# Scan: the softplus parts go through two PSUM banks, and dt*u moves from VectorE to GpSimd

### What does this kernel compute?

```python
ssm = jnp.einsum('btd,ed->bte', u, xproj_w)
dt_r, Bm, Cm = (ssm[..., :R], ssm[..., R:R + N], ssm[..., R + N:])
dt = jax.nn.softplus(jnp.einsum('btr,dr->btd', dt_r, dtproj_w) + dtproj_b)
dA  = jnp.exp(dt[..., None] * A)
dBu = (dt * u)[..., None] * Bm[:, :, None, :]
h = dA_t * h + dBu_t                    # for each token t
y = jnp.einsum('bdn,bn->bd', h, C_t)    # and y = y + u * Dp afterwards
```

### What was edited?

- The two halves of ScalarE's pieces are joined into single 734-column instructions (Abs, Exp, Square, Relu, Ln), so ACT_PIECE_AT has 9 entries where there were 13.
- Square and Ln write to `pre2`, which is PSUM banks 6 and 7, and a new ScalarE piece writes Relu(xdt) there. VectorE's three softplus pieces read it as one operand; the third is now a plain add.
- The product dt*u goes from VectorE to GpSimd (`step`), after state 12 of the slot before. The drives wait for it on `dtu_done`.
- Bank 6 is no longer a decay bank: there are three (banks 3 to 5) where there were four.
- The pieces stand at other places. TensorE's two matmuls for dt (banks 7 and 6) now follow ScalarE's copy of `ssm` alone and stand at n = 1; its first matmul waits for VectorE's pieces of the slot before. The gating is at j = 5, where it was at j = 4.

```diff
-PD = 4
+PD = 3
-GATE_AT = 4
-PE_PIECE_AT = (0, 3, 4)
-ACT_PIECE_AT = (3, 5, 6, 5, 6, 6, 7, 7, 8, 8, 9, 11, 11)
-DVE_PIECE_AT = (19, 24, 26, 28)
+GATE_AT, DTU_AT = 5, 12
+PE_PIECE_AT = (0, 1, 1)
+ACT_PIECE_AT = (3, 5, 5, 6, 6, 7, 7, 10, 12)
+DVE_PIECE_AT = (16, 20, 24)
...
+        pre2 = psum[:, 3072:4096].rearrange("p (h t) -> p h t", h=2)[:, :, 0:TC]
...
         def scan_pool(pool, l):
 
+            def step(S):
+                pool.wait_ge(pre_dve, PD * (S + 1))
+                at = (S % SLOTS) * UW
+                nc.gpsimd.tensor_tensor(dtu[S % 2], dt_[S % 2], U[:, at:at + UW],
+                                        ALU.mult).then_inc(dtu_done, 1)
+
+            pool.wait_ge(silu_done, 48 * (l + 1) + 4)
+            step(SLOTS * l)
...
                         if k == 0:
-                            pool.wait_ge(pre_dve, PD * S + 4)
+                            pool.wait_ge(dtu_done, S + 1)
...
+                    if n == DTU_AT and s + 1 < SLOTS:
+                        step(S + 1)
...
         def pre_pe(pe, l, slot, piece):
 
             S = SLOTS * l + slot
-            if S > 0 or piece > 0:
-                pe.wait_ge(pre_act, 3 * S + piece)
+            if piece > 0:
+                pe.wait_ge(pre_act, 3 * S + 1)
+            elif S > 0:
+                pe.wait_ge(pre_dve, PD * S)
...
-                    bank(7), mw[l][:, W_DT + 128 * (piece - 1):W_DT + 128 * piece], ssm[S % 3],
+                    bank(8 - piece), mw[l][:, W_DT + 128 * (piece - 1):W_DT + 128 * piece],
+                    ssm[S % 3],
...
-            elif piece < 9:
-
-                act.wait_ge(sp_exp, 2 * S + half + 1)
-                nc.scalar.activation(dt_[q][:, cols], spl[:, cols], ACT.Square,
+            elif piece == 5:
+
+                act.wait_ge(sp_exp, S + 1)
+                nc.scalar.activation(pre2, wide(spl), ACT.Square,
                                      bias=ringc[:, 29:30]).then_inc(sp_sq, 1)
-            elif piece < 11:
-
-                nc.scalar.activation(dtu[q][:, cols], spl[:, cols], ACT.Relu,
-                                     bias=vec[:, V_CUT:V_CUT + 1])
+            elif piece == 6:
+
+                if S >= 2:
+                    act.wait_ge(pool_dbu, NP * (S - 1))
+                    act.wait_ge(dbu_done, NV * (S - 1))
+                nc.scalar.activation(dtu[q], spl, ACT.Relu,
+                                     bias=vec[:, V_CUT:V_CUT + 1]).then_inc(sp_mask, 1)
+            elif piece == 7:
+
+                act.wait_ge(pre_dve, PD * S + 1)
+                nc.scalar.activation(pre2, wide(spl), ACT.Ln, bias=1.0,
+                                     scale=1.0 / LEAD).then_inc(sp_ln, 1)
             else:
 
-                act.wait_ge(pre_dve, PD * S + 1)
-                nc.scalar.activation(spl[:, cols], spl[:, cols], ACT.Ln, bias=1.0,
-                                     scale=1.0 / LEAD).then_inc(sp_ln, 1)
+                act.wait_ge(pre_dve, PD * S + 2)
+                nc.scalar.activation(pre2, wide(xdt), ACT.Relu).then_inc(sp_relu, 1)
 
         def decay_bank(j):
 
-            return bank(3 + j % 4)
+            return bank(3 + j % 3)
...
-            if 32 * S + j >= 4:
-                act.wait_ge(scanned, 32 * S + j - 3)
+            if 32 * S + j >= 3:
+                act.wait_ge(scanned, 32 * S + j - 2)
...
-                nc.vector.scalar_tensor_tensor(dt_[q], dt_[q], 1.0 / LEAD - 0.0625 / LEAD ** 4, spl,
-                                               ALU.add, ALU.mult).then_inc(pre_dve, 1)
+                dve.wait_ge(sp_sq, S + 1)
+                nc.vector.scalar_tensor_tensor(wide(dt_[q]), pre2, 1.0 / LEAD - 0.0625 / LEAD ** 4,
+                                               wide(spl), ALU.add, ALU.mult).then_inc(pre_dve, 1)
             elif piece == 1:
 
 
-                nc.vector.copy_predicated(dt_[q], dtu[q].bitcast(mybir.dt.int32),
-                                          spl).then_inc(pre_dve, 1)
-            elif piece == 2:
+                nc.vector.copy_predicated(wide(dt_[q]), wide(dtu[q].bitcast(mybir.dt.int32)),
+                                          pre2).then_inc(pre_dve, 1)
+            else:
+                dve.wait_ge(sp_relu, S + 1)
                 dve.wait_ge(pre_dve, PD * S + 2)
-                nc.vector.scalar_tensor_tensor(dt_[q], xdt, 0.0, dt_[q], ALU.max,
-                                               ALU.add).then_inc(pre_dve, 1)
-            else:
-                dve.wait_ge(pre_dve, PD * S + 3)
-                nc.vector.tensor_tensor(dtu[q], dt_[q], U[:, slot * UW:(slot + 1) * UW],
-                                        ALU.mult).then_inc(pre_dve, 1)
+                nc.vector.tensor_tensor(wide(dt_[q]), pre2, wide(dt_[q]),
+                                        ALU.add).then_inc(pre_dve, 1)
...
             if n == 0:
-                dve.wait_ge(pre_dve, PD * S + 4)
+                dve.wait_ge(dtu_done, S + 1)
```

More of the change, by code:

```diff
@@ L185, in bank, with wide @@
             return psum[:, 512 * i:512 * i + n]
+        def wide(v):
+            return v.rearrange("p (h t) -> p h t", h=2)
+        pre2 = psum[:, 3072:4096].rearrange("p (h t) -> p h t", h=2)[:, :, 0:TC]
         def col(l, i):
@@ L209, in fusion_program @@
                              "sp_exp", "sp_ln"))
-        sp_abs = sem("sp_abs")
+        sp_abs, sp_mask, dtu_done = sem("sp_abs"), sem("sp_mask"), sem("dtu_done")
+        sp_relu = sem("sp_relu")
         spare = sem("spare")
@@ L457, in scan_pe @@
                         rep_b(pe, l, s + 1, 0)
-                    if n in PE_PIECE_AT and s + 1 < SLOTS:
-                        pre_pe(pe, l, s + 1, PE_PIECE_AT.index(n))
+                    for piece, at in enumerate(PE_PIECE_AT):
+                        if at == n and s + 1 < SLOTS:
+                            pre_pe(pe, l, s + 1, piece)
                     if n >= 2:
@@ L834, in pre_act_piece @@
             q = S % 2
-            half = (piece + 1) % 2
-            cols = slice(half * TC, (half + 1) * TC)
             if piece == 0:
@@ L843, in pre_act_piece @@
             elif piece < 3:
+                half = piece - 1
                 act.wait_ge(pre_mm, 3 * S + piece + 1)
-                nc.scalar.activation(xdt[:, cols], bank(7), ACT.Identity,
+                nc.scalar.activation(xdt[:, half * TC:(half + 1) * TC], bank(7 - half),
+                                     ACT.Identity,
                                      bias=col(l, M_DTB + half)).then_inc(pre_act, 1)
[L847 to L853, removed]
+            elif piece == 3:
+                act.wait_ge(pre_act, 3 * S + 3)
+                nc.scalar.activation(spl, xdt, ACT.Abs).then_inc(sp_abs, 1)
+            elif piece == 4:
+                act.wait_ge(sp_abs, S + 1)
+                nc.scalar.activation(spl, spl, ACT.Exp, scale=-1.0,
@@ L879, in decay @@
                 act.wait_ge(pre_dve, PD * S + 3)
-            if 32 * S + j >= 4:
-                act.wait_ge(scanned, 32 * S + j - 3)
-            nc.scalar.activation(decay_bank(j), dt_[S % 2][:, half * TC:(half + 1) * TC], ACT.Exp,
+            if 32 * S + j >= 3:
+                act.wait_ge(scanned, 32 * S + j - 2)
+            nc.scalar.activation(decay_bank(32 * S + j), dt_[S % 2][:, half * TC:(half + 1) * TC], ACT.Exp,
                                  scale=col(l, M_A + half * NS + n)).then_inc(da_ready, 1)
@@ L1096, in pre_dve_piece @@
             if piece == 0:
-                dve.wait_ge(sp_sq, 2 * S + 2)
-                nc.vector.scalar_tensor_tensor(dt_[q], dt_[q], 1.0 / LEAD - 0.0625 / LEAD ** 4, spl,
-                                               ALU.add, ALU.mult).then_inc(pre_dve, 1)
+                dve.wait_ge(sp_sq, S + 1)
+                nc.vector.scalar_tensor_tensor(wide(dt_[q]), pre2, 1.0 / LEAD - 0.0625 / LEAD ** 4,
+                                               wide(spl), ALU.add, ALU.mult).then_inc(pre_dve, 1)
             elif piece == 1:
-                nc.vector.copy_predicated(dt_[q], dtu[q].bitcast(mybir.dt.int32),
-                                          spl).then_inc(pre_dve, 1)
-            elif piece == 2:
+                nc.vector.copy_predicated(wide(dt_[q]), wide(dtu[q].bitcast(mybir.dt.int32)),
+                                          pre2).then_inc(pre_dve, 1)
+            else:
+                dve.wait_ge(sp_relu, S + 1)
                 dve.wait_ge(pre_dve, PD * S + 2)
-                nc.vector.scalar_tensor_tensor(dt_[q], xdt, 0.0, dt_[q], ALU.max,
-                                               ALU.add).then_inc(pre_dve, 1)
-            else:
-                dve.wait_ge(pre_dve, PD * S + 3)
-                nc.vector.tensor_tensor(dtu[q], dt_[q], U[:, slot * UW:(slot + 1) * UW],
-                                        ALU.mult).then_inc(pre_dve, 1)
+                nc.vector.tensor_tensor(wide(dt_[q]), pre2, wide(dt_[q]),
+                                        ALU.add).then_inc(pre_dve, 1)
         def drive(dve, l, s, n):
@@ L1143, in scan_dve @@
```

(8 more changed lines are left out.)

### What did one profiled run look like?

How to read it: one execution, slowest core, us unless ns; L and a number is a source line. 1 busy time by engine, 2 the same in 40 slices (tenths; PEclk the granted TensorE clock), 3 DMA queues, 4 the chain that set the end, 5 groups by cost and what they waited for, 6 DMA issues and landing times. The chain is left out here.

```text
span 1964.3 us, 19309 instructions
## 1 busy us (share of the span) xinstructions
PE 1520.4 (77%) x5412; PEld 848.3 (43%) x5412; DVE 1398.1 (71%) x1836; ACT 843.4 (43%) x1603; POOL 968.6 (49%) x946
## 2 busy tenths in 40 slices
PE   8777777777777788777777777777859969999959
PEld 4433343333333344334333333333433328569732
DVE  1339999999999973499999999999445462831156
ACT  0564444444444425644444444444234433511124
POOL 0007887878877870378788788878500010000000
PEclk9988888888888898888888888888979986997679
DMA  6013333333333310233333333333200000001000
GB/s 251 1 37 89 90 91 88 92 87 90 90 89 86 93 54 1 71 89 91 88 90 90 89 89 90 89 86 92 66 1 0 1 1 1 1 1 40 0 1 24
DMA packets 84350, 123.64 MB, mean 63 GB/s; under 512 B 10585, under 2 KB 83033, under 8 KB 83289
## 3 DMA queue, kind: packets, MB, share of 16 engines
q1 hardware_dynamic: 84251, 122.49, 22.7%
HBM read 120.20 MB, written 2.25 MB: 62 GB/s over the span
## 5 line engine op out<-in xcount | busy, mean ns | idle before, releaser
L882 ACT ACTIVATE psum<-big,mw 128x367 f32<-128x367 f32 x768 | 430.5, 566 | 476.5 <-DVE big L1169 472.5
L437 PE MATMUL psum<-big,cst 128*128 128x367 f32 x768 | 328.7, 540 | 83.1 <-POOL big L338 65.1
L1169 DVE TENSOR_TENSOR_SCAN big<-psum,big 128x367 f32<-128x367 f32 x432 | 388.8, 937 | 0.2
L338 POOL TENSOR_TENSOR big<-big,hn 128x367 f32<-128x367 f32 x256 | 236.1, 941 | 123.2 <-PE psum L437 80.9
L437 PE MATMUL psum<-nb,cst 128*128 128x367 f32 x768 | 296.4, 511 | 0.1
L425 PE MATMUL psum<-big,cst 128*128 128x367 f32 x288 | 138.3, 566 | 162.4 <-DVE big L1126 162.4
L437 PEld LDWEIGHTS psum<-big,cst 128*128 128x128 f32 x768 | 155.6, 216 | 242.0 <-POOL big L338 137.3
L338 POOL TENSOR_TENSOR nb<-big,hn 128x367 f32<-128x367 f32 x256 | 237.7, 950 | 28.3 <-PE psum L437 21.0
L326 POOL TENSOR_TENSOR hn<-big,hn 128x734 f32<-128x734 f32 x84 | 132.4, 1576 | 226.6 <-DVE big L1112 226.6
L1169 DVE TENSOR_TENSOR_SCAN big<-psum,big,hn 128x367 f32<-128x367 f32 x224 | 215.9, 964 | 3.0 <-ACT psum L882 1.6
L437 PEld LDWEIGHTS psum<-nb,cst 128*128 128x128 f32 x768 | 157.4, 207 | 108.9 <-issue 20.1
(11 more groups left out here) (221 smaller groups left out, 2203.3 us busy)
## 6 DMA issues: line engine op xcount, KB each, us to landing
hn<-bc_rows SPq DMA_DIRECT2D x424, 183.5 KB, 3.1
big<-bc_rows SPq DMA_DIRECT2D x128, 183.5 KB, 3.0
big<-in_x SPq DMA_DIRECT2D x4, 2176.0 KB, 18.4
mw<-in_mw SPq DMA_DIRECT2D x2, 852.0 KB, 17.8
big<-in_e SPq DMA_DIRECT2D x1, 1682.5 KB, 7.1
big<-in_e SPq DMA_DIRECT2D x1, 1364.0 KB, 7.1
out_h<-H SPq DMA_DIRECT2D x6, 183.5 KB, 1.9
big<-in_inp SPq DMA_DIRECT2D x1, 1024.0 KB, 16.4
```

What stands on the lines that cost most here:

```text
L338: nc.gpsimd.tensor_tensor(prod[j % 4], HB[:, j, :], csb[g % 6], ALU.mult).then_inc(hc_done, 1)
L437: nc.tensor.matmul(bank(half), ident, prod[j % 4], start=(n == 0), stop=(n == NS - 1)).then_inc(y_acc, 1)
L882: nc.scalar.activation(decay_bank(j), dt_[S % 2][:, half * TC:(half + 1) * TC], ACT.Exp, scale=col(l, M_A + half * NS + n)).then_inc(da_re ...
L1169: nc.vector.tensor_tensor_scan(HB[:, j, :], decay_bank(j), driven[:, half * TC:(half + 1) * TC], 0.0 if first else HB[:, j, TC - 1:TC], AL ...
```

### How long did it take before?

| | before |
|---|---|
| time, median of 3 runs | 1963.39 us |
| profiled execution, its own time | 1966.16 us |
| its span in the profile | 1964.3 us |
| VectorE (DVE) busy | 1398.1 us (71%) |
| TensorE (PE) busy | 1520.4 us (77%) |
| GpSimd (POOL) busy | 968.6 us (49%) |
| ScalarE (ACT) busy | 843.4 us (43%) |
| granted TensorE clock, mean | 0.872 |

### Did it help?

Faster: a run takes 5.1% less time than it did.

The changed kernel takes 1862.14 us (median of 4 runs, 1854.63 to 1872.26) against 1963.39 us before: a ratio of 0.9488, with a 95% interval of 0.9438 to 0.9539. That is 101 us faster, where 144 us were predicted, and 7 us above the upper end of the range.

What follows compares the result with a forecast made beforehand. VectorE was taken to set the pace in the two scans, with GpSimd a second limit. Slots fall from 49.3 to 42.9 us: 22 x 6.4 = 141 us, plus some 3 us from two first slots, gives 1819 us (1786 to 1855).

Steps and rivals of the forecast that it cites:

- Two SBUF operands are being held back by GpSimd: VectorE's softplus parts in the scans: GpSimd delays two-SBUF-operand instructions; the main one takes 6178 ns at median, 923 at shortest.
- Three instructions at 0.9 us, 7.0 us less VectorE work a slot: VectorE per slot: 9.8 us removed, 2.8 us added with one PSUM operand; net 7.0 us, allowing a 42.3 us slot.
- GpSimd gets 1.6 us more, 41.8 us of work: GpSimd per slot: about 40.2 us of work plus one 734-wide product of 1.6 us, making it a second limit.
- The new couplings give back about 0.6 us a slot: Scan slots: TensorE's wait for ScalarE's copy and having three decay banks cost about 0.6 us, for a 42.9 us slot.
- the bad case: PSUM operands free nothing and TensorE's wait costs 1.5 us in 22 slots: 1996 us; chance of slower 0.04.
- Three decay banks and wide ScalarE pieces: Between ScalarE and the scans: only three decay banks with 734-wide parts, counted within the 0.6 us given back per slot.
- coupling term: The 0.6 us a slot given back in the scans by TensorE's new wait and the three decay banks together.

### Why was the prediction right in its direction and wrong in its size?

The kernel became 101 us faster (1963.39 to 1862.14 us). The prediction was 1819 us, in a range of 1786 to 1855.

**Main cause of the gain.** In each slot VectorE had four 734-wide instructions with two SBUF operands, and GpSimd, which reads SBUF for its products nearly all the time, held them back. The first of them took 6178 ns in the median before and 896 ns with one operand in PSUM; the shortest one of before, 923 ns, shows what it costs undisturbed. With that operand alone put back to SBUF the kernel took 1944.42 us, 82 us more than the changed kernel, and the instruction 80 us more over the 24 slots. With dt*u alone put back on VectorE, again with two SBUF operands, it took 1939.46 us, 77 us more. The two sum to more than the 101 us. That each alone makes VectorE late, and that what waits for it is partly the same, would explain this; the two were not undone together.

**"Two SBUF operands are being held back by GpSimd": right.** It was read from one slot, in which VectorE finished 0.8 us after GpSimd fell idle. It was so in all 22 slots of the kernel before that run beside GpSimd, and again in all 22 with the operand put back: 0.78 us.

**"Three instructions at 0.9 us, 7.0 us less VectorE work a slot": right.** They took 0.90, 0.96 and 0.90 us. VectorE's busy time fell by 6.9 us a slot over three slots (137.4 to 116.7 us in all) and by 155 us over the span.

**"GpSimd gets 1.6 us more, 41.8 us of work": too much.** Its 40.2 us of before was the whole span's 968.6 us over 24 slots (40.4, in fact), of which 19 us lie outside the scans; in three slots GpSimd was busy for 118.8 us, 39.6 a slot. It was 39.6 again after the change. The new product took 1.49 us, but most products by C became shorter, 903 to 905 ns where they had taken 941 to 950, once VectorE's instructions had no second SBUF operand. This error went the other way from the next one.

**"The new couplings give back about 0.6 us a slot": this step failed.** The prediction named the right chain (TensorE waits for ScalarE's copy at n = 3 ahead of the last sums, and the gating and GpSimd's third product wait behind it) and even priced it at 1.5 us, but only for the bad case. It stopped VectorE for 1.5 us and GpSimd for 3.5 to 4.0 us in 20 of the 24 slots. With ScalarE's copy moved from n = 3 to n = 1 and nothing else, the slot fell from 44.4 to 41.3 us and the kernel from 1862.14 to 1796.75 us, 65 us (58 between the two profiled spans, at the same clock). So the wait cost some 2.8 to 3.1 us a slot where 0.6 were forecast for all couplings. The price of 1.5 us is VectorE's stop; GpSimd stops for more than twice as long and is busy for 39.6 of the 44.4 us. That GpSimd could not catch up is read from these numbers, not tried by itself. Moving TensorE's two dt matmuls from n = 1 to n = 3, behind the copy, gained only 20 us (1842.27 us): they then held up the next sums, in one slot for 2.17 us at the lower clock, and GpSimd stopped 2.9 us there.

**"Three decay banks and wide ScalarE pieces" as a part of these couplings: open.** Spreading ScalarE's wide pieces changed the time by 3 us to the worse with the wait in place and by 2.4 us to the better without it, so their bunching costs next to nothing. The three banks and the width itself were not tried. VectorE's idle time just ahead of its scans, between 800 and 1200 us, rose from 1.8 us before to 21.1 us after the change, and was 14.1 us with the copy at n = 1.

**TensorE's clock: not in the prediction.** In the scans the granted clock rose from 0.87 to 0.97 and 0.98. Before, it was at 0.50 for the 6.8 us that followed one held-back instruction, during which TensorE had worked for 1.67 of 5.49 us; with that instruction's operand put back to SBUF it was 0.91. So the rise goes with the cause above, and some of the gain may come through it. No run changed the clock alone. The nearest to a price is the changed kernel with the wide pieces spread, whose first scan took 525.4 us at 0.98 and whose second, with the same work, 535.5 us at 0.95.

Without that wait the time is 1797 us, near the 1806 us that the sum gives without its coupling term (22 x 7.0 + 3 = 157 us). That nearness is partly luck: GpSimd's predicted 41.8 us of work would not have fitted into the measured slot of 41.3 us, and the clock was left out.

The runs of the changed kernel spread over 18 us (1854.6 us at a granted clock of 0.933, 1857.6 at 0.935, 1866.7 at 0.927, 1872.3 at 0.921), where those with the copy at n = 1 spread over 3.4 us (0.929 to 0.932). Whether the wait makes the time depend on the clock was not tried.

### What carries over to other kernels?

When GpSimd multiplies from SBUF without pause, look at every VectorE instruction with two SBUF operands: compare its shortest and its median duration, and if they lie far apart, bring one operand through PSUM or move the instruction to GpSimd. When a change reorders pieces on in-order engines, follow each new wait to every engine that stands behind it, and price it at the one with the least slack (here argued from the busy times, not tried). If an order costs a wait, move the producer earlier before moving the consumer later: here that was worth 65 us against 20.

### What did the runs show of the hardware?

- A held-back VectorE instruction did not get its turn between two GpSimd instructions that followed each other closely. In the kernel before it waited through the five that began after it, with 5.2 us from its start to GpSimd's end (1034.01 to 1039.21), and ended 0.8 us after the last; so it was in all 22 slots that run beside GpSimd. The Trainium skill, "SBUF — State Buffer", section "SBUF: two separate sides", calls the pair of ports that the two engines share an exclusive lock that is kept for a whole instruction while the other engine blocks; the trace agrees with the blocking, and shows it outlast one instruction.
- It goes the other way too: GpSimd's products took 941 to 950 ns beside VectorE's two-operand instructions, single ones up to 1709 ns, and 903 to 905 ns (at most 1006) without them.
- TensorE's granted clock was 0.50 right after a hold of VectorE in which TensorE had worked for 1.67 of 5.49 us, and 1.00 again from 1046.3 us on. Over the scans it was 0.87 to 0.88 with these holds and 0.97 to 0.98 in the changed kernel, without them.
